# Attention and routed FFN on one core: the second norm, the routing steps and the projections' timetable moved by slots, and 66 extra products on TensorE between the last scores and the first expert tile

## The chip, the cores and the metric

The kernel runs on one core of one Trainium2 chip. The metric is the device time of one execution, in microseconds (us). Engines are named as in the profile: PE is TensorE, DVE is VectorE, ACT is ScalarE, POOL is GpSimd, SP is SyncE, which issues most DMAs.

## What is computed

Cut to what matters (B = 8 batches, 256 tokens of 256 channels, 16 heads of 16, 8 experts of 1024, two experts per token):

```python
x = x + xattn(layernorm(x), ctx, ctx, Wq, bq, Wk, bk, Wv, bv, Wo, bo)
#   softmax(q k^T / 4) v for each head, then out @ Wo.T + bo
x = x + ffn(layernorm(x), Wr, W1, b1, W2, b2)
#   probs = softmax(x @ Wr.T); the two largest per token, scaled to sum 1, weigh
#   gelu(x @ W1[e].T + b1[e]) @ W2[e].T + b2[e] of their experts
```

## The kernel before

**Attention in head slots.** The program of every engine is a loop over slots g from -36 to 151 (`FIRST` to `LATE` - 1). Slots 0 to 127 are the 8 x 16 heads. In slot g, PE writes the scores of head g to banks 0 or 1 (L462), DVE takes their row maxima (L921), 15 slots later PE writes the transposed scores with the maxima subtracted (L474), and ACT takes their exponential (L715). PE may start the scores of head g only when the maxima of head g-2 are taken. Every four heads PE multiplies by the values (L487), ACT copies (L721), PE turns (L495) and DVE divides by the sums (L947, L951). Everything else of a batch b is hung at a fixed offset: a step with the constant `S` is done in slot S + 16 b, on the engine that does it, at a fixed place among that slot's steps. An engine takes its instructions strictly in this order, so a step that has to wait holds up all behind it. I call g mod 16 the slot of the batch: offset 45 is slot 13.

**The second half of a batch.** After the output projection (PE L515, offsets 41 and 42), DVE adds the residual (`X1_ADD`, 43, L960), takes the second norm's statistics (`LN2`, 43 and 44, L902 to L913), POOL forms 1/sqrt (`ROOT2`, 44, L1137 and L1139), ACT normalizes both halves (`NORM2`, 45 and 46, L761) into `x_residual`, POOL splits the result into two fp16 parts (`SPLIT`, 47, L1195 and L1197). PE transposes (`ROWT`, 51, L583), ACT copies (`ROWT_OUT`, 52, L768), PE forms the router's logits (`LOGIT`, 54, L593 to L595), DVE picks the two experts (`TOP`, `HOT`, 55 to 57, L974 to L997), POOL raises e to the gap (`GAP_EXP`, 58, L1184), DVE forms the weights (59, 60), PE the ranks in each expert's list (`RANK`, 64, L602 to L606), DVE the row numbers (`PLACE`, 65 and 66, L1020 to L1033), and POOL writes the rows to their experts' lists in DRAM (`SCATTER`, 69 to 72, L1204).

**Expert weights.** 32 chunks are loaded to `weights_in`, ACT writes their high fp16 part (`W_HIGH`, slots 6 + 4 n, L779) and DVE the low part one slot later (`W_LOW`, L970).

**PSUM banks.** Bank 6 is used in turn by several transposes, banks 4 and 5 by the values; the ranks take bank 4, the logits bank 5 (`bank_uses`). Before a bank is written, PE waits for the read of what was written to it last.

**Expert tiles.** After slot 151 come 39 tiles of 128 routed rows. For each, PE transposes the rows (L626), multiplies by W1 (L642 to L644, into banks 0 to 3), ACT takes gelu (L800), DVE splits (L1051, L1053), PE multiplies by W2 (L669 to L671), DVE weighs (L1066, L1073), and POOL adds the rows to the output with an indirect DMA (L1213). The slots from 152 on are put into the tiles: `late(slot, t, k)` runs slot 152 + 4 t + k at the k-th place in tile t. The first 13 tiles need batches 0 to 4 alone, tile 13 and those after it need all (`BEFORE`, `NA`); two tables of tiles are made on DVE (`TABLE_A`, `TABLE_B`).

## Time and profile before

| | us |
|---|---|
| median of 3 runs (lowest, highest) | 518.18 (517.13, 518.29) |
| the profiled execution | 517.27 |
| its span, first to last instruction | 515.5 |
| busy: PE, DVE, ACT, POOL | 435.8, 350.6, 272.4, 183.6 |
| mean granted TensorE clock | 0.893 |

The span is 1.8 us shorter than the time of the same execution. PE is busy for 85% of the span, but its busy time is longer where its clock is low. A stretch of the trace is read with the granted clock beside the busy times; 1.00 is 2.4 GHz and 0.50 is 1.2 GHz.

### The profile page before, as it was taken

To read this page: it belongs to the slowest core of one execution; us is meant where nothing else is said; L and a number is where in the kernel's file an instruction comes from. 1 tells how busy PE (TensorE), PEld (TensorE's weight loads), DVE (VectorE), ACT (ScalarE), POOL (GpSimd) and SP (SyncE) were. 2 spreads that over 40 slices of the span, in tenths; PEclk is the share of its full clock that TensorE was granted. 3 is DMA by queue.
4 is the path that set the end of the run, shared out by engine and by line. 5 is a ranking of instruction groups with operands and counts; after the bars stand their busy time and mean duration, and the time that the engine had idled before them with its cause. 6 is when DMAs were issued, how large, how long until landed. Compare 5 with 4: busy or idle time off the path is not lost.

```text
span 515.5 us, 13873 instructions
## 1 busy us (share of the span) xinstructions
PE 435.8 (85%) x4602; PEld 322.8 (63%) x4602; DVE 350.6 (68%) x821; ACT 272.4 (53%) x657; POOL 183.6 (36%) x189
## 2 busy tenths in 40 slices
PE   7479899877858887949768599998999999999991
PEld 5334444443524453414357489888999999999990
DVE  2276987876867767676454648796677677677670
ACT  4244987964847574656524345444554554554540
POOL 4362141523536263424250343453232322322322
PEclk9785999996978999675759789999999999999996
DMA  6766877753936442424360133344323333233221
GB/s 212 203 189 184 231 212 217 188 181 93 260 120 171 119 147 62 147 64 145 102 213 1 12 86 55 75 101 97 56 46 53 55 50 50 54 48 52 46 32 22
DMA packets 49268, 57.37 MB, mean 111 GB/s; under 512 B 4912, under 2 KB 43952, under 8 KB 49072
## 3 DMA queue, kind: packets, MB, share of 16 engines
q1 hardware_dynamic: 42048, 46.91, 31.2%
q0 software_dynamic: 7152, 9.57, 11.2%
q8 instruction: 40, 0.66, 0.5%
q14 instruction: 28, 0.23, 0.2%
HBM read 37.06 MB, written 19.34 MB: 109 GB/s over the span
## 4 chain that ended last, share of the span: by engine, by line
PE 59%; DVE 16%; issue 8%; DMA 6%; ACT 4%; SPq 2%; POOL 2%; DVEq 1%; ACTq 0%; POOLq 0%
PE bank L515 6%; PE banks L642 6%; PE banks L644 6%; PE banks L643 6%; PE banks L462 5%; PE bank L487 5%; PE bank L505 5%; PE bank L669 5%; PE bank L670 5%; PE bank L671 5%; DVE expert_weights L970 3%; DVE maxima L921 3%; DMA out_x<-wqkv,area 2%; DVE stats L902 2%; PE bank L626 1%
## 5 line engine op out<-in xcount | busy, mean ns | idle before, releaser
L921 DVE TENSOR_REDUCE maxima<-banks 128x2 f32<-128x512 f32 x128 | 85.7, 684 | 47.0 <-PE banks L462 46.5
L1213 POOL DMA_INDIRECT out_x<-wqkv,area x39 | 62.1, 1592 | 144.7 <-DVE wqkv L1073 126.7
L715 ACT ACTIVATE area<-banks 128x512 f32<-128x512 f32 x128 | 75.7, 597 | 47.3 <-PE banks L474 45.7
L669 PE MATMUL bank<-expert_weights,area 128*128 x312 | 85.7, 275 | 5.9 <-DVE area L1053 5.7
L800 ACT ACTIVATE area<-banks,bias 128x128 f32<-128x128 f32 x312 | 85.7, 382 | 6.5 <-PE banks L644 1.4
L671 PE MATMUL bank<-expert_weights,area 128*128 x312 | 85.6, 274 | 0.0
L670 PE MATMUL bank<-expert_weights,area 128*128 x312 | 85.6, 274 | 0.0
L789 ACT ACTIVATE wqkv<-bank 128x512 f16<-128x512 f16 x39 | 23.3, 599 | 111.1 <-PE bank L626 111.1
L1051 DVE TENSOR_SCALAR area<-area 128x512 f16<-128x512 f32 x78 | 35.3, 453 | 49.5 <-ACT area L800 49.4
L462 PE MATMUL banks<-area,expert_weights 48*128 48x256 f16 x256 | 51.9, 296 | 15.7 <-DVE maxima L921 14.8
L642 PE MATMUL banks<-wqkv,area 128*128 128x128 f16 x320 | 56.9, 223 | 2.0 <-DVE area L1082 1.2
L643 PE MATMUL banks<-wqkv,area 128*128 128x128 f16 x320 | 57.0, 224 | 0.0
L644 PE MATMUL banks<-wqkv,area 128*128 128x128 f16 x320 | 57.0, 224 | 0.0
L1053 DVE SCALAR_TENSOR_TENSOR area<-area 128x512 f16<-128x512 f32 x78 | 54.8, 703 | 2.7
L970 DVE SCALAR_TENSOR_TENSOR expert_weights<-weights_in,expert_weights 128x1024 f16<-128x1024 f32 x32 | 42.8, 1339 | 18.8 <-ACT expert_weights L779 18.8
L474 PE MATMUL banks<-expert_weights,area 49*128 49x256 f16 x256 | 53.5, 300 | 0.7 <-ACT area L715 0.6
L642 PE MATMUL banks<-wqkv,weights_in 128*128 128x128 f16 x304 | 53.8, 223 | 0.2 <-issue 0.2
L643 PE MATMUL banks<-wqkv,weights_in 128*128 128x128 f16 x304 | 53.7, 223 | 0.0
L644 PE MATMUL banks<-wqkv,weights_in 128*128 128x128 f16 x304 | 53.7, 223 | 0.0
L462 PEld LDWEIGHTS banks<-area,expert_weights 48*128 48x128 f16 x256 | 14.5, 97 | 56.1 <-DVE maxima L921 35.1
L487 PE MATMUL bank<-area,expert_weights 128*32 128x256 f32 x512 | 41.6, 451 | 6.6 <-DVE logits L974 5.3
L505 PE MATMUL bank<-area,wqkv 128*128 128x256 f32 x128 | 42.3, 464 | 3.3 <-ACT area L738 1.7
(152 smaller groups left out, 912.1 us busy)
## 6 DMA issues: line engine op xcount, KB each, us to landing
weights_in<-in_w SPq DMA_DIRECT2D x32, 512.0 KB, 4.2
area<-routed_rows SPq DMA_DIRECT2D x39, 136.0 KB, 2.1
area<-k_parts SPq DMA_DIRECT2D x16, 192.0 KB, 3.9
expert_weights<-q_parts SPq DMA_DIRECT2D x16, 192.0 KB
x_in<-in_x SPq DMA_DIRECT2D x8, 256.0 KB, 3.8
area<-in_ctxT SPq DMA_DIRECT2D x8, 256.0 KB
...
```

The lines of the kernel that those rows point to most:

```text
L462: last = mm(S_b[h % 2][:, j, :], Qs[at, QSLOT[b], h // 2, j * P:(j + 1) * P], Ks[at, QSLOT[b], h // 2, :], start=True, stop=True)
L487: last = mm(O_b[quad % 2][32 * i:32 * (i + 1), :], Vs[:, b % VR, k, 4 * quad + i, :], Pe[:, (4 * quad + i) % PR, k, :], start=k == 0, stop ...
L505: last = mm(ps[:, c, :], w[:, k, c * P:(c + 1) * P], src[:, k, :], start=k == 0, stop=k == KC - 1)
L642: mm(ps, hi, xT[:, p, 2 * k, :], start=k == 0, stop=False)
L643: mm(ps, hi, xT[:, p, 2 * k + 1, :], start=False, stop=False)
L644: last = mm(ps, lo, xT[:, p, 2 * k, :], start=False, stop=k == KC - 1)
L669: mm(ps, hl[:, p, m, :], w_hi, start=m == 0, stop=False)
L670: mm(ps, hh[:, p, m, :], w_hi, start=False, stop=False)
L671: last = mm(ps, hh[:, p, m, :], w_lo, start=False, stop=m == MC - 1)
L715: A(Pe[:, h % PR, :, :], T_b[h % 2], ACT.Exp, scale=float(D) ** -0.5).then_inc(s_exp_done, 1)
L800: A(h32[:, m, :], up_b[t % 2][:, m, :], ACT.Gelu, bias=b1_s[:, ds(e * MC + m, 1)], scale=1 / (XS * WS)).then_inc(s_gelu_done, 1)
L921: V.tensor_reduce(mx[:, :].rearrange("p (i s h j) -> p i s h j", i=2, s=2, j=JT)[:, h // 8, h % 2, h % 8 // 2, :], S_b[h % 2], X, ALU.max) ...
```

## The change

Four things are changed; instructions of attention and of the tiles stay as they are.

1. **Offsets.** `ROOT2` goes from 44 to 46, `NORM2` from 45 and 46 to 48 and 49, `SPLIT` from 47 to 56, `ROWT` from 51 to 63, `LOGIT` from 54 to 68, the weights from 59 to 73, `RANK` from 64 to 74, `PLACE` from 65 to 75, `SCATTER` from 69 to 77. Batches 5 to 7 have some of these steps up to 10 slots sooner than that (the `..._SOONER` tuples). The late slots end three later. Weight chunks are loaded one slot later.
2. **Buffers.** The second norm is written over its own input `x1`, no longer to `x_residual`. So NORM2 waits for the store of x1 to the output, and the next X1_ADD waits for SPLIT. The load of the next residual waits for X1_ADD only and moves from offset 33 to 29. The logits move from bank 5 to bank 6.
3. **Tables on ACT.** In slots before 152 the exponential of the gap is taken on ACT. In slot 150 ACT takes the gelu of one column, which nobody reads, so the gelu table is loaded there.
4. **Extra products.** From slot 130 to 151 PE multiplies three times a 128x128 by a 128x256 fp16 tile into bank 0 at the end of each slot: 22 x 3 = 66 products, which nobody reads.

```diff
-FIRST, LATE, LAST = -36, H * (B - 1) + 40, H * (B - 1) + 73
+FIRST, LATE, LAST = -36, H * (B - 1) + 40, H * (B - 1) + 76
...
-RES_IN, RES_BIAS = 33, 41
-LN2, ROOT2, NORM2, SPLIT = (43, 44), 44, (45, 46), 47
-ROWT, ROWT_OUT, LOGIT, TOP, HOT, GAP_EXP = 51, 52, 54, (55, 56), 57, 58
-WEIGHT, RANK, PLACE, SCATTER = (59, 60), 64, (65, 66), (69, 70, 71, 72)
+RES_IN, RES_BIAS = 29, 41
+LN2, ROOT2, NORM2, SPLIT = (43, 44), 46, (48, 49), 56
+SPLIT_SOONER = (0, 0, 0, 0, 0, 4, 6, 6)
+ROWT, ROWT_OUT, LOGIT, TOP, HOT, GAP_EXP = 63, 64, 68, (69, 70), 71, 72
+WEIGHT, RANK, PLACE, SCATTER = (73, 74), 74, (75, 76), (77, 78, 79, 80)
+ROWT_SOONER, CHOICE_SOONER, PLACE_SOONER = (0, 0, 0, 0, 0, 7, 10, 9), (0, 0, 0, 0, 0, 6, 6, 6), (0, 0, 0, 0, 0, 7, 0, 5)
...
-W_LOAD = [-30, -29] + [g - 6 for g in W_HIGH[2:-2]] + [H * (B - 1) + 28, H * (B - 1) + 29]
+W_LOAD = [-30, -29] + [g - 5 for g in W_HIGH[2:-2]] + [H * (B - 1) + 28, H * (B - 1) + 29]
...
-        xn2 = x_res
+        xn2 = x1
...
-                     ("rowT", 6, ROWT, s_rowT_read, 1, 1), ("logit", 5, LOGIT, s_logit_read, 1, 1), ("rank", 4, RANK, s_rank_read, 1, 1),
+                     ("rowT", 6, ROWT, s_rowT_read, 1, 1), ("logit", 6, LOGIT, s_logit_read, 1, 1), ("rank", 4, RANK, s_rank_read, 1, 1),
...
-                        sp.wait_ge(s_row_parts, b)
+                        sp.wait_ge(s_x1_read, b)
...
+                if g == H * B + 2:
+                    pe.wait_ge(s_max_done, H * B)
+                    pe.wait_ge(s_w_high, 1)
...
+                if H * B + 2 <= g < LATE:
+                    for n in range(3):
+                        mm(bank[0][:, 0:2 * P], Wx[:, 0, 0:P], Wx[:, 0, 0:2 * P], start=True, stop=True)
...
                         act.wait_ge(s_rstd2, b + 1)
+                        act.wait_ge(s_x1_out, 16 * (b + 1))
...
+                if g < LATE and (b := batch_at(g, GAP_EXP, sooner=CHOICE_SOONER)) is not None:
+                    act.wait_ge(s_gap, b + 1)
+                    if b > 0:
+                        act.wait_ge(s_pair_weight, b)
+                    A(eg[:, :], gap[:, :], ACT.Exp).then_inc(s_exp_gap, 1)
+                if g == LATE - 2:
+                    act.wait_ge(s_minus_half, 1)
+                    A(gelu_ready[:, :], minus_half[:, 0:1], ACT.Gelu).then_inc(s_gelu_table, 1)
...
-                        dve.wait_ge(s_x1_out, 16 * b)
-                        dve.wait_ge(s_xn2_done, 2 * b)
+                        dve.wait_ge(s_row_parts, b)
```

**How instructions move.** On ACT, around the second norm of batch 1 (`x_attended,minus_mean_rstd,rstd` is NORM2; `area<-banks` the exponential of a head; `expert_weights<-weights_in` W_HIGH; `values_sums` the copy after a product by the values). Before:

```order
L721 ACTIVATE values_sums<-bank 128x256
L761 ACTIVATE x_residual<-x_attended,minus_mean_rstd,rstd 128x256
L715 ACTIVATE area<-banks 128x512
L761 ACTIVATE x_residual<-x_attended,minus_mean_rstd,rstd 128x256
L779 ACTIVATE expert_weights<-weights_in 128x1024
L715 ACTIVATE area<-banks 128x512
L700 ACTIVATE q_or_k<-bank,bias_qkv 128x256 x2
```

After:

```order
L733 ACTIVATE values_sums<-bank 128x256
L727 ACTIVATE area<-banks 128x512
L800 ACTIVATE expert_weights<-weights_in 128x1024
L727 ACTIVATE area<-banks 128x512
L712 ACTIVATE q_or_k<-bank,bias_qkv 128x256 x2
L727 ACTIVATE area<-banks 128x512
L774 ACTIVATE x_attended<-x_attended,minus_mean_rstd,rstd 128x256
L781 ACTIVATE x_attended_T<-bank 128x1024
L727 ACTIVATE area<-banks 128x512
```

NORM2 stood ahead of the next exponential and of W_HIGH; now both, and the copies of the projection, stand ahead of it.

On PE, around the ranks of batch 0 (`both_hot`; 32x256 x8 are products by the values, 128x256 x2 the scores of a head). Before:

```order
L495 MATMUL bank<-ident,values_sums 128x128 x2
L462 MATMUL banks<-area,expert_weights 128x256 x2
L474 MATMUL banks<-expert_weights,area 128x256 x2
L602 MATMUL bank<-both_hot,strict_tri 128x8
L603 MATMUL bank<-both_hot,strict_tri 128x8
L604 MATMUL bank<-both_hot,ones 128x8
L605 MATMUL bank<-both_hot,ones 128x8
L606 MATMUL bank<-both_hot,ones 128x8
L487 MATMUL bank<-area,expert_weights 32x256 x8
```

After:

```order
L521 MATMUL bank<-wo,area 128x256 x2
L611 MATMUL bank<-both_hot,strict_tri 128x8
L612 MATMUL bank<-both_hot,strict_tri 128x8
L613 MATMUL bank<-both_hot,ones 128x8
L614 MATMUL bank<-both_hot,ones 128x8
L615 MATMUL bank<-both_hot,ones 128x8
L468 MATMUL banks<-area,expert_weights 128x256 x2
L480 MATMUL banks<-expert_weights,area 128x256 x2
L540 MATMUL bank<-ident,x_in 128x128 x4
L501 MATMUL bank<-ident,values_sums 128x128 x2
L468 MATMUL banks<-area,expert_weights 128x256 x2
L480 MATMUL banks<-expert_weights,area 128x256 x2
```

The ranks leave slot 0, where the third product by the values was just being turned, and stand in slot 10, behind the second half of the output projection.

On PE in the last slots, with the extra products (L621). Before:

```order
L515 MATMUL bank<-wo,area 128x256 x2
L474 MATMUL banks<-expert_weights,area 128x256 x2
L495 MATMUL bank<-ident,values_sums 128x128 x2
L474 MATMUL banks<-expert_weights,area 128x256 x2
L487 MATMUL bank<-area,expert_weights 32x256 x8
L474 MATMUL banks<-expert_weights,area 128x256 x4
```

After:

```order
L621 MATMUL banks<-expert_weights 128x256 x3
L480 MATMUL banks<-expert_weights,area 128x256 x2
L501 MATMUL bank<-ident,values_sums 128x128 x2
L621 MATMUL banks<-expert_weights 128x256 x3
L480 MATMUL banks<-expert_weights,area 128x256 x2
L493 MATMUL bank<-area,expert_weights 32x256 x8
L621 MATMUL banks<-expert_weights 128x256 x3
L480 MATMUL banks<-expert_weights,area 128x256 x2
L621 MATMUL banks<-expert_weights 128x256 x3
```

Three extra products now stand between the work of any two slots.

## Rows read from the trace of the kernel before

**Rows 1.** Busy time by batch; columns: PE, PEld, DVE, ACT, POOL, PEclk, DMA, GB/s
```profile
67.20:91.50 24.30, 22.90 (x201) 12.01 (x190) 19.85 (x42) 19.38 (x39) 9.13 (x12) 1.00 0.67 198
91.50:117.30 25.80, 19.95 (x177) 10.87 (x175) 21.56 (x60) 19.73 (x38) 10.30 (x13) 0.96 0.66 185
117.30:149.40 32.10, 24.74 (x203) 13.29 (x203) 23.08 (x65) 20.10 (x38) 14.09 (x17) 0.87 0.58 166
149.40:179.10 29.70, 25.39 (x202) 13.45 (x203) 21.08 (x64) 16.96 (x33) 11.47 (x14) 0.83 0.54 153
179.10:203.30 24.20, 19.43 (x192) 10.39 (x193) 17.87 (x55) 15.91 (x33) 12.39 (x14) 1.00 0.38 111
203.30:226.90 23.60, 19.06 (x171) 8.77 (x172) 16.60 (x53) 12.99 (x27) 8.58 (x10) 0.73 0.35 114
```

**Rows 2.** The timeline around the end of batch 3, four engines
```profile
111.58 0.16 DVE L913 TENSOR_SCALAR rstd<-mean_var 128x2 f32<-128x2 f32 x1
...
112.81 0.60 ACT L761 ACTIVATE x_residual<-x_attended,minus_mean_rstd,rstd 128x256 f32<-128x256 f32 x1 [2.84 <-POOL minus_mean_rstd L1139]
...
115.36 2.01 DVE L970 SCALAR_TENSOR_TENSOR expert_weights<-weights_in,expert_weights 128x1024 f16<-128x1024 f32 x1 [1.46 <-ACT expert_weights L779]
...
118.78 0.29 DVE L951 TENSOR_TENSOR area<-bank,one_by_sum 128x128 f32<-128x128 f32 x1
...
119.12 0.19 PE L602 MATMUL bank<-both_hot,strict_tri 128*128 128x8 bf16 x1 [4.78 <-DVE area L951]
```

**Rows 3.** Waits from 67 to 229 us: total us, times, longest
```profile
ACT x_residual L761 <- POOL minus_mean_rstd L1139: 16.3, 6, 3.3
...
PE bank L602 <- DVE area L951: 11.2, 4, 4.8
...
PE bank L487 <- DVE logits L974: 5.3, 5, 1.3
```

**Rows 4.** Fourteen slots of batch 3 without such a wait; columns as Rows 1
```profile
93.20:113.20 20.00, 17.25 (x163) 9.58 (x161) 17.25 (x52) 14.63 (x28) 6.22 (x9) 1.00 0.82 231
```

**Rows 5.** The chain of waits through slot 11 of batch 3, DVE's long slot
```profile
107.21 0.69 DVE x_attended L960
107.92 0.75 DVE stats L902 x2
108.67 1.13 DVE expert_weights L970
110.19 0.68 DVE maxima L921
```

**Rows 6.** From the last scores to the tiles; columns as Rows 1
```profile
226.90:258.00 31.10, 23.54 (x164) 10.27 (x163) 17.43 (x60) 18.22 (x33) 10.86 (x12) 0.61 0.34 103
258.00:264.60 6.60, 2.92 (x26) 2.49 (x27) 4.13 (x12) 2.95 (x4) 2.61 (x4) 0.50 0.78 277
264.60:276.60 12.00, 10.74 (x112) 9.99 (x113) 2.53 (x3) 3.77 (x9) 3.92 (x3) 0.69 0.24 78
276.60:300.10 23.50, 15.97 (x170) 13.56 (x167) 16.42 (x45) 7.22 (x24) 6.26 (x7) 0.78 0.11 24
300.10:354.90 54.80, 51.12 (x705) 47.32 (x703) 42.15 (x101) 25.99 (x82) 24.93 (x18) 1.00 0.38 81
354.90:493.00 138.10, 138.10 (x1900) 131.17 (x1901) 102.10 (x173) 69.47 (x225) 38.74 (x25) 1.00 0.31 52
```

**Rows 7.** The timeline of PE and ACT at the waits of that stretch
```profile
231.40 0.19 PE L602 MATMUL bank<-both_hot,strict_tri 128*128 128x8 bf16 x1 [3.27 <-DVE area L951]
...
254.83 0.60 ACT L761 ACTIVATE x_residual<-x_attended,minus_mean_rstd,rstd 128x256 f32<-128x256 f32 x1 [1.82 <-POOL minus_mean_rstd L1139]
...
274.01 1.28 ACT L800 ACT_TABLE_LOAD   x1 [0.25 <-issue]
...
285.85 0.60 ACT L761 ACTIVATE x_residual<-x_attended,minus_mean_rstd,rstd 128x256 f32<-128x256 f32 x1 [6.81 <-POOL minus_mean_rstd L1139]
```

**Rows 8.** PE by line and shape, 226.9 to 258.0 us: busy, mean ns
```profile
L474 PE MATMUL banks<-expert_weights,area 49*128 49x256 f16 x31 | 7.3, 363 | 0.0
```

More of the change, by code:

```diff
@@ L51 @@
 BEFORE, NA = 5, 13
-TABLE_A, TABLE_B = [H * (BEFORE - 1) + PLACE[1] + 1 + i for i in range(4)], [H * (B - 1) + PLACE[1] + 1 + i for i in range(4)]
+TABLE_A, TABLE_B = [H * (BEFORE - 1) + PLACE[1] + 1 + i for i in range(4)], [H * (B - 1) + PLACE[1] - PLACE_SOONER[-1] + 1 + i for i in range(4)]
 PR, VR, XB, ROUTE = 8, 4, 6, 11
@@ L246, in head_at, with batch_at @@
             return divmod(g - lag, H) if 0 <= g - lag < H * B else None
-        def batch_at(g, offset, own=None, whose=0):
+        def batch_at(g, offset, own=None, whose=0, sooner=None):
             if own is not None and g in (own, offset + H * whose):
                 return whose if g == own else None
+            if sooner is not None:
+                return next((b for b in range(B) if offset + H * b - sooner[b] == g), None)
             b, rest = divmod(g - offset, H)
@@ L283, in cross_attention_moe @@
             for b in range(B):
[L284 removed]
+                slot = first_use.get(name, at) if b == 0 else at + H * b - sooner.get(name, [0] * B)[b]
                 bank_log.append((slot, name, b, no if slot < LATE else 7, read, per * b + plus))
@@ L574, in slot @@
                     last.then_inc(s_bo_mm, 1)
-                if (b := batch_at(g, ROWT)) is not None:
+                if (b := batch_at(g, ROWT, sooner=ROWT_SOONER)) is not None:
                     if before := bank_read_before("rowT", b):
@@ L584, in slot @@
                     last.then_inc(s_rowT_mm, 1)
-                if (b := batch_at(g, LOGIT)) is not None:
+                if (b := batch_at(g, LOGIT, sooner=CHOICE_SOONER)) is not None:
                     if before := bank_read_before("logit", b):
@@ L596, in slot @@
                     last.then_inc(s_logit_mm, 1)
-                if (b := batch_at(g, RANK)) is not None:
+                if (b := batch_at(g, RANK, sooner=PLACE_SOONER)) is not None:
                     if before := bank_read_before("rank", b):
@@ L971, in slot @@
                                            op0=ALU.mult, op1=ALU.subtract).then_inc(s_w_low, 1)
-                if (b := batch_at(g, TOP[0])) is not None:
+                if (b := batch_at(g, TOP[0], sooner=CHOICE_SOONER)) is not None:
                     dve.wait_ge(s_logit_mm, b + 1)
@@ L978, in slot @@
                     last.then_inc(s_route_steps, 1)
-                if (b := batch_at(g, TOP[1])) is not None:
+                if (b := batch_at(g, TOP[1], sooner=CHOICE_SOONER)) is not None:
                     dve.wait_ge(s_route_steps, ROUTE * b + 1)
@@ L986, in slot @@
                     V.tensor_tensor(gap[:, :], top[:, :, 1], top[:, :, 0], ALU.subtract).then_inc(s_gap, 1)
-                if (b := batch_at(g, HOT)) is not None:
+                if (b := batch_at(g, HOT, sooner=CHOICE_SOONER)) is not None:
                     dve.wait_ge(s_route_steps, ROUTE * b + 2)
@@ L997, in slot @@
                     V.tensor_tensor(both[:, :, :], hot[:, :, 0, :], hot[:, :, 1, :], ALU.add).then_inc(s_both_hot, 1)
-                if (b := batch_at(g, WEIGHT[0])) is not None:
+                if (b := batch_at(g, WEIGHT[0], sooner=CHOICE_SOONER)) is not None:
                     dve.wait_ge(s_exp_gap, b + 1)
@@ L1004, in slot @@
                     V.tensor_tensor(wt[:, :, 1], wt[:, :, 0], eg[:, :], ALU.mult).then_inc(s_pair_weight, 1)
-                if (b := batch_at(g, WEIGHT[1])) is not None:
+                if (b := batch_at(g, WEIGHT[1], sooner=CHOICE_SOONER)) is not None:
                     rows = rows_b[b % 2]
@@ L1014, in slot @@
                     V.tensor_copy(rows[:, :, R_ID].bitcast(i32), tok[:, b * JT:(b + 1) * JT]).then_inc(s_route_steps, 1)
-                if (b := batch_at(g, PLACE[0])) is not None:
+                if (b := batch_at(g, PLACE[0], sooner=PLACE_SOONER)) is not None:
                     dve.wait_ge(s_rank_mm, b + 1)
@@ L1023, in slot @@
                     V.tensor_tensor(base[:, :], ps[:, JT * E:(JT + 1) * E], base[:, :], ALU.add).then_inc(s_rank_read, 1)
-                if (b := batch_at(g, PLACE[1])) is not None:
+                if (b := batch_at(g, PLACE[1], sooner=PLACE_SOONER)) is not None:
                     V.tensor_tensor(hp[:, :, :, :], hot[:, :, :, :],
@@ L1178, in slot @@
                                     ALU.add).then_inc(s_res_ready, 1)
-                if (b := batch_at(g, GAP_EXP)) is not None:
+                if g >= LATE and (b := batch_at(g, GAP_EXP, sooner=CHOICE_SOONER)) is not None:
                     pool.wait_ge(s_gap, b + 1)
                     pool.wait_ge(s_euler, 1)
-                    if b > 0:
-                        pool.wait_ge(s_pair_weight, b)
+                    pool.wait_ge(s_pair_weight, b)
                     G.tensor_tensor(eg[:, :], euler[:, :], gap[:, :], ALU.pow).then_inc(s_exp_gap, 1)
@@ L1187, in slot @@
                     inverse_root(rstd2, shift2, b, s_rooted2, s_rstd2)
-                if (b := batch_at(g, SPLIT)) is not None:
+                if (b := batch_at(g, SPLIT, sooner=SPLIT_SOONER)) is not None:
                     pool.wait_ge(s_xn2_done, 2 * (b + 1))
@@ L1198, in slot @@
                 for k in range(2 * JT):
-                    if (b := batch_at(g, SCATTER[k])) is not None:
+                    if (b := batch_at(g, SCATTER[k], sooner=PLACE_SOONER)) is not None:
                         if k == 0:
```

9 lines of the change are left out of this document (5 added, 4 removed).

## Prediction

> **What bounds the kernel now.** I read the busy times by batch first, then the chain of waits, then the timeline where the chain changes engine. Rows 1 cut attention at the first maxima of each batch (2 to 7). A batch of sixteen heads takes from 23.6 to 32.1 us though the work of batches 3, 4 and 5 is nearly the same, and in none of them is an engine busy throughout: DVE, the fullest, is busy 21.56 of 25.8 and 23.08 of 32.1 us [rows 1]. So attention is bound by waits between engines. [rows 2] show the costly one. DVE gives the variance at 111.58. ACT, which takes its instructions in order, has stood 2.84 us for POOL's 1/sqrt (L761), with the next exponential and W_HIGH (L779) behind it. DVE's L970 waits 1.46 us for that W_HIGH and takes 2.01 us; only behind it stands the division L951 (118.78) that frees bank 4, and the ranks on PE (L602) wait for that bank, 4.78 us, with scores and values queued behind them. The wait of L761 falls 6 times between 67 and 229 us, that of L602 four times (11.2 us), a third, of L487 for the logits in bank 5, five times (5.3 us) [rows 3]. The clock adds to it: batches 4 and 5, which begin or end with such a hole, were granted 0.87 and 0.83 of full speed, batches 2 and 6 the whole of it [rows 1].
>
> Behind the last scores nothing is full either. From 226.9 us (last maxima) to 258.0 (last product by the values) the clock is 0.61; tile 0 begins at 264.6, tile 2 at 276.6, tile 4 at 300.1, tile 13 at 354.9, and the 25 tiles from 13 to 38 take 138.1 us, 5.52 each, with PE busy throughout [rows 6]. There, and there only, PE is the bound.
>
> **The change part by part.**
>
> *Attention, batches 2 to 7.* NORM2 goes to slots 0 and 1, three slots behind the variance, ROOT2 waits two slots: L761's wait goes, and with it the late W_HIGH and L970. RANK goes to slot 10, where bank 4 was read in slot 8: L602's wait goes. LOGIT goes to bank 6 and slot 4: L487's wait goes. What is late next is DVE itself: slot 11, with X1_ADD, the statistics and a W_LOW, holds it from 107.21 to the next maxima at 110.19, 3.0 us, and with its own maxima 3.6 [rows 5]. That stays; the weights (0.5 us) leave it and PLACE (0.3) comes in. What a batch is worth without the three waits I take from fourteen slots of batch 3 that have neither of the first two: 20.0 us at full clock [rows 4], 20.0 x 16 / 14 = 22.9. I use it for batches 3, 4 and 5: 25.8 + 32.1 + 29.7 - 3 x 22.9 = 18.9 us gained. It can't be much less, since DVE is busy 17.25 of those 20.0. Batch 2 has the wait of L761 and a late L970 but no ranks: 2.8 of its 24.3 us. Batch 6 never had the long hole; a wait for the logits and a shorter one for the ranks, 2.1 of 24.2. Batch 7 begins at the low clock (0.73): 1.6 of 23.6 [rows 1]. Sum 25.4 us.
>
> Against it stand new waits. In slot 12 PE's product by the values needs bank 4, which PLACE now reads at the end of DVE's long slot 11. Before, PE could work on through slots 12 and 13 (some 2.7 us) and then wait; now it waits first. Where those slots also hold projections (batches 4 and 5) that costs about 0.6 us each, in the lighter ones nothing. ROOT2 stands behind the first scatter (1.3 us) on POOL, and NORM2 behind the store of x1, so ACT may still wait some 0.5 us in each of six batches. Together 4 us, between 0 and 12 (half of L761's old wait, 16.3 us [rows 3], again). I take 21 us for attention, between 13 and 29.
>
> On the moved SPLIT: L970 took 2.01 us in [rows 2] while POOL split its rows, against 1.13 in [rows 5]. The Trainium skill (SBUF — State Buffer, the port pair that DVE and GpSimd share) says that a DVE instruction with two SBUF inputs and a POOL instruction lock each other out for their whole length. The rows agree. SPLIT moves from behind the W_LOW of slot 15 to behind that of slot 7; by that rule the 0.9 us would be paid in slot 7 instead, and the sum would stay as it is, or lose 5 us in six batches if it is paid twice.
>
> *Slots 128 to 144, 31.1 us.* Two waits go: the ranks of batch 4, 3.27 us, and NORM2 of batch 6 ahead of the last exponential, 1.82 us [rows 7], 5.1 together. The extra products are new. The nearest row is L474, also fp16 by 256 columns: 31 in 7.3 us, 0.235 each at a clock of 0.61 [rows 8], so about 0.21 at the low and 0.11 at the full clock if they go as the columns do. 45 of the 66 fall in these slots: 5 us at the full, 9.5 us at the low clock. PE is busy 23.5 of 31.1 us there [rows 6], so 5.1 + 2.5 us of holes can take half of them. What they can give is the clock: 23.5 us of work at 0.61 would be some 16 at 1.00. Bounds: all at full clock, 31.1 - 5.1 - 7.5 + 3 = 21.5 us; all at the low clock, 31.1 - 5.1 + 9.5 = 35.5. The stretch before it, batch 7, still has DVE's long slot, behind which PE waits and the clock was low (0.73 [rows 1]), so I expect the low clock at the start and the full one later, nearer the middle: 27 us, 4 gained.
>
> From 258.0 to 264.6, tile 0 waits for its rows, which are loaded behind the 1 MB of b2 (`area<-in_b`), and that is loaded behind the last product by the values. None of it is changed: 6.6 us again. The last 21 products are hidden there, if PE isn't late.
>
> *Tiles 0 to 4, 35.5 us.* NORM2 of batch 7 moves from tile 1 to tile 2. Before, ACT stood 6.81 us for it in the middle of tile 1's gelu [rows 7], PE behind it, and the clock fell to 0.78 [rows 6]. Tiles 2 to 4 took 23.5 us; two tiles at 5.52 and some 0.5 of logits make 11.5. The table load (1.28 us [rows 7]) leaves the path to the first gelu. Tiles 0 to 2 took 12.0 us at a mean clock of 0.69, that is, 0.62 of the time at the low clock; PE, busy 10.74 us [rows 6], would do the part done there in half the time, some 3 us less, so 9 us at the full clock. I take 22 of 35.5, 13.5 gained, between 9 and 15.
>
> The Trainium skill (ScalarE: Activation LUTs, What ACT_TABLE_LOAD costs) adds a drain of 1.38 us to each load, 2.66 in all. By the row the gain is 1.3 us, by the page it would be 1.4 us more; no run here shows the drain apart.
>
> *Tiles 4 to 38.* The routing of batches 6 and 7 moves about one tile back, but takes the same instructions. Tiles 4 to 13 took 54.8 us, 5.1 more than 9 x 5.52; I leave that. Tile 13 needs all scatters, now about 7 us later; they had more than 10 us to spare. 0, between -2 and +3.
>
> **Sum.** 21 + 4 + 13.5 = 38.5 us. The profiled execution took 517.3, so 478.8; the median is 0.9 higher, so about 479.
>
> **The rivals.**
>
> *All of it comes and the clock stays full* from the last scores on: 29 + 9.5 + 15 = 53.5 us, 464. Against it: the clock was 0.50 from 258.0 on although PE had dense stretches before. The Trainium skill (TensorE: Matmul & The Clock Gate, HAM oscillation) has idle gaps lower the clock and steady products raise it; if that were all, the extra products would give this time.
>
> *The wait moves.* ACT still waits for POOL and PE for PLACE: attention gains 10 instead of 21, the rest 2 + 12. 494. For it: DVE is busy 84% of batch 3 [rows 1], so any lateness of it is passed on.
>
> *The extra products don't lift the clock.* 66 at 0.21 are 14 us in PE's queue, with nobody served: slots 128 to 144 take 35.5 us instead of 27, tiles 0 to 4 2.5 more: 479 + 11 = 490.
>
> *Slower than before: ROOT2 behind the scatters.* POOL's four scatters of an earlier batch stand in slots 13 to 0, ROOT2 in 14. If PLACE is late, ROOT2, NORM2, the copy for ROWT on ACT and then the maxima's turn in bank 6 on PE all wait for it. Four scatters are 5.2 us; in all of eight batches that is 42 us against a gain of 38.5: 521. It decides where ACT's wait for POOL at the new NORM2 is over 5 us on the mean (it was 16.3 / 6 = 2.7 [rows 3]). Against it: PLACE ends in slot 12, and only one scatter stands ahead of ROOT2.
>
> *The change does nothing of the kind*: the holes are made by the DVE alone, and the waits shift to it. Then batches 4 and 5 would stay near 30 us. Batch 6, with the same order and 24.2 us, speaks against it; it is within the last but two.
>
> **How the numbers follow.** Forecast 479: 0.52. Full gain, 464: 0.13. The wait moves, 494: 0.17. Clock stays low, 490: 0.14. Slower, 521: 0.04. The forecast's own range is 468 to 490; to hold 8 in 10 it reaches from 463 to 496. What a measurement can tell from no change is 0.3%, 1.6 us. Faster 0.95, same 0.01, slower 0.04.
>
> **What would show it.** In the profile after: batches 3 to 5 near 23 us, clock above 0.95; no wait over 1 us of NORM2 for POOL, none of the ranks for L951's line; a new wait of the values' product for PLACE in slot 12. From the last maxima to the last product by the values some 27 us, the products near 0.11 each; tiles 0 to 4 in 22 us, without a wait of ACT for POOL. I'm wrong if a batch stays above 26 us, if the products take 0.2 each to the end, or if tiles 4 to 13 take over 58 us.

## The result and the profile after it

The changed kernel takes 495.21 us (median of 4 runs, 492.91 to 496.12), the kernel before 518.23 (517.13 to 518.7): ratio 0.955, interval 0.951 to 0.959. That is 23.0 us gained where I forecast 39, at the slow edge of the range. Here and below the ratios leave out disturbed executions and the medians do not, so that a ratio may be a few tenths of a per cent off the quotient of two medians. The profiled execution has a span of 494.1 us against 515.5.

The busy times by batch, cut at the same kinds of events as [rows 1] and [rows 6] (first maxima of batches 2 to 7, then last maxima, last product by the values, tile 0, tile 5, tile 13; tile 5 began at 307.1 us before; columns PE, PEld, DVE, ACT, POOL, PEclk, DMA, GB/s):

```profile
67.70:89.20 21.50, 21.13 (x192) 11.15 (x186) 18.98 (x43) 18.50 (x37) 7.06 (x10) 1.00 0.74 225
89.20:110.20 21.00, 20.56 (x183) 11.39 (x186) 19.39 (x42) 18.47 (x38) 9.12 (x12) 1.00 0.85 230
110.20:137.50 27.30, 24.21 (x211) 13.12 (x203) 22.74 (x64) 19.57 (x40) 11.80 (x15) 0.87 0.65 194
137.50:164.20 26.70, 23.58 (x199) 12.80 (x195) 21.77 (x63) 18.01 (x38) 12.36 (x15) 0.87 0.60 170
164.20:187.10 22.90, 20.38 (x195) 11.05 (x199) 17.71 (x54) 15.13 (x32) 10.20 (x12) 0.90 0.35 106
187.10:208.00 20.90, 16.57 (x161) 7.41 (x161) 16.65 (x53) 13.22 (x28) 6.71 (x8) 0.83 0.38 122
...
208.00:236.50 28.50, 26.96 (x223) 13.34 (x222) 15.02 (x56) 18.69 (x34) 9.81 (x12) 0.79 0.38 118
236.50:249.20 12.70, 6.04 (x43) 4.44 (x43) 7.86 (x32) 4.90 (x8) 7.48 (x8) 0.67 0.55 163
249.20:285.90 36.70, 29.09 (x363) 26.23 (x361) 18.05 (x47) 13.59 (x40) 9.80 (x10) 0.88 0.15 39
285.90:332.60 46.70, 45.52 (x634) 42.41 (x631) 39.98 (x101) 22.19 (x72) 24.34 (x17) 1.00 0.43 97
```

Batches 2 to 7 fall from 159.7 to 140.3 us: 19.4 gained, forecast 21. But the gain lies elsewhere: batch 2 is as I said (21.5), batches 3 and 7 are faster (21.0 and 20.9, where I said 22.9 and 22.0), batch 6 is slower (22.9 for 22.1), and batches 4 and 5 stay at 27.3 and 26.7, where I said 22.9 and 0.6 for the new wait. Slots 128 to 144 gain 2.6. From the last product by the values to tile 0 it is 12.7 instead of 6.6 us: 6.1 lost. From tile 0 to tile 5 it is 36.7 instead of 42.5. Four readings follow that split.

*The waits of [rows 3]* (67 to 208 us; total, times, longest). Those three lines are gone: NORM2 (now L774), the ranks (L611) and the values' product for the logits no longer stand among the waits of ACT and PE. In their place:

```profile
PE bank L493 <- DVE next_row L1043: 10.7, 4, 2.9
```

*Slot 12 of batch 4*, PE and DVE:

```profile
128.83 1.51 PE L493 MATMUL bank<-area,expert_weights 128*32 128x256 f32 x12 [2.86 <-DVE next_row L1043]
...
125.89 0.68 DVE L980 TENSOR_TENSOR x_attended<-bank,x_residual 128x512 f32<-128x512 f32 x1
...
127.28 1.21 DVE L990 SCALAR_TENSOR_TENSOR expert_weights<-weights_in,expert_weights 128x1024 f16<-128x1024 f32 x1
128.40 0.17 DVE L1040 TENSOR_TENSOR rank_row<-bank,next_row 128x16 f32<-128x16 f32 x1
128.60 0.17 DVE L1043 TENSOR_TENSOR next_row<-bank,next_row 128x8 f32<-128x8 f32 x1
```

PLACE needs 0.4 us of DVE, but stands behind X1_ADD, the statistics and W_LOW; the product by the values waits 2.86 us for bank 4. PE is granted the low level (1.2 GHz, not 2.4) from 128.1 to 134.9 us and, at the same wait of the next batch, from 155.4 to 162.2.

*The road to tile 0*, POOL, SP and PE:

```profile
238.23 0.97 POOL L1223 DMA_INDIRECT routed_rows<-rows,pair_row  x1 [0.30 <-issue]
242.96 0.61 POOL L1214 CAST rows<-x_attended 128x512 f16<-128x512 f32 x1 [3.76 <-DMA routed_rows<-rows,pair_row]
...
236.54 0.33 SPq L411 DMA_DIRECT2D area<-in_b  x1
244.29 5.96 SPq L428 DMA_DIRECT2D area<-routed_rows  x6
...
244.91 1.01 PE L592 MATMUL bank<-ident,rows 128*128 128x128 f16 x8 [4.85 <-issue]
```

The last scatter of batch 4 goes out at 238.23 and lands before 242.96. Until then SPLIT of batch 6 (L1214) may not overwrite the rows buffer. ROWT (L592) on PE waits 4.85 us for SPLIT, with OT of batch 7 (the transpose of its attention output) behind it in the queue. And SP may not load tile 0's rows (L428), though b2 (L411) was issued at 236.54.

*NORM2 of batch 7*, ACT, SP and PE:

```profile
275.61 0.60 ACT L774 ACTIVATE x_attended<-x_attended,minus_mean_rstd,rstd 128x256 f32<-128x256 f32 x1 [6.85 <-DMA out_x<-x_attended]
...
272.58 0.34 SPq L428 DMA_DIRECT2D area<-routed_rows  x1
272.97 0.60 SPq L400 DMA_DIRECT2D out_x<-x_attended  x1
...
278.18 0.36 PE L681 MATMUL bank<-expert_weights,area 128*128 x1 [5.26 <-DVE area L1073]
```

ACT stands 6.85 us there as it stood 6.81 in [rows 7], now for a DMA. NORM2 writes over x1, so it waits for the store of x1; SP issues that (L400) at 272.97 behind the load of tile 6's rows, and that load waits until tile 0's addition to the output has landed. PE's hole of 5.26 us stands between tile 4 (272.5) and tile 5 (285.9).

### The profile page after: what moved, and what is told of

Read it like the earlier page. It is cut to its first block, busy times and chain, and to the rows that moved or that the text cites. A ratio compares the mean times of both kernels' runs of the same rounds, so it can differ in the third digit from the quotient of the medians.

```text
span 494.1 us, 14015 instructions
## 1 busy us (share of the span) xinstructions
PE 434.4 (88%) x4668; PEld 323.8 (66%) x4668; DVE 348.5 (71%) x821; ACT 270.8 (55%) x664; POOL 178.6 (36%) x183
## 3 DMA queue, kind: packets, MB, share of 16 engines
q0 software_dynamic: 7152, 9.57, 11.6%
## 4 chain that ended last, share of the span: by engine, by line
PE 62%; DVE 14%; DMA 8%; issue 7%; ACT 3%; SPq 2%; POOL 1%; DVEq 1%; POOLq 0%; ACTq 0%
PE bank L511 7%; PE banks L468 6%; PE banks L654 5%; PE banks L655 5%; PE bank L493 5%; PE banks L656 5%; PE bank L681 5%; PE bank L682 5%; PE bank L683 5%; PE bank L521 4%; DMA out_x<-wqkv,area 4%; DVE maxima L942 3%; DVE expert_weights L990 3%; PE bank L638 1%; PE banks L480 1%
## 5 line engine op out<-in xcount | busy, mean ns | idle before, releaser
L810 ACT ACTIVATE wqkv<-bank 128x512 f16<-128x512 f16 x39 | 23.3, 598 | 103.5 <-PE bank L638 103.5
L1223 POOL DMA_INDIRECT routed_rows<-rows,pair_row x32 | 35.1, 1096 | 63.4 <-DVE pair_row L1053 56.7
L654 PE MATMUL banks<-wqkv,area 128*128 128x128 f16 x320 | 56.3, 222 | 1.2 <-ACT wqkv L810 0.8
L655 PE MATMUL banks<-wqkv,area 128*128 128x128 f16 x320 | 56.3, 222 | 0.0
L656 PE MATMUL banks<-wqkv,area 128*128 128x128 f16 x320 | 56.3, 222 | 0.0
L654 PE MATMUL banks<-wqkv,weights_in 128*128 128x128 f16 x304 | 51.9, 219 | 0.0
L655 PE MATMUL banks<-wqkv,weights_in 128*128 128x128 f16 x304 | 51.9, 219 | 0.0
L656 PE MATMUL banks<-wqkv,weights_in 128*128 128x128 f16 x304 | 51.9, 219 | 0.0
L990 DVE SCALAR_TENSOR_TENSOR expert_weights<-weights_in,expert_weights 128x1024 f16<-128x1024 f32 x32 | 40.5, 1267 | 15.1 <-ACT expert_weights L800 15.0
L493 PE MATMUL bank<-area,expert_weights 128*32 128x256 f32 x512 | 39.5, 432 | 11.8 <-DVE next_row L1043 11.8
```

The lines of the kernel that those rows point to most:

```text
L493: last = mm(O_b[quad % 2][32 * i:32 * (i + 1), :], Vs[:, b % VR, k, 4 * quad + i, :], Pe[:, (4 * quad + i) % PR, k, :], start=k == 0, stop ...
L654: mm(ps, hi, xT[:, p, 2 * k, :], start=k == 0, stop=False)
L655: mm(ps, hi, xT[:, p, 2 * k + 1, :], start=False, stop=False)
L656: last = mm(ps, lo, xT[:, p, 2 * k, :], start=False, stop=k == KC - 1)
```

## The experiments

The beginning, up to the first maxima of batch 2, varied from 65.8 to 70.2 us between kernels that do the same there. So beside the ratio I give the **rest**, the profiled span behind that point: 448.3 us before, 426.4 for the changed kernel. It comes from one execution each. In four kernels that do the same up to the last maxima (the changed one, and below the one with the store sooner, the one without extra products and the one with twice as many) batches 2 to 7 took 140.3, 143.2, 143.2 and 139.9 us. So a difference of some 3 us between two rests shows nothing by itself. Most of it is batch 7 (20.9 to 24.3 us).

**The ranks one slot sooner.** PLACE gets ahead of DVE's long slot. The second line leaves batches 5 to 7 where they were.

```
-WEIGHT, RANK, PLACE, SCATTER = (73, 74), 74, (75, 76), (77, 78, 79, 80)
+WEIGHT, RANK, PLACE, SCATTER = (73, 74), 73, (74, 75), (76, 77, 78, 79)
...
-ROWT_SOONER, CHOICE_SOONER, PLACE_SOONER = (0, 0, 0, 0, 0, 7, 10, 9), (0, 0, 0, 0, 0, 6, 6, 6), (0, 0, 0, 0, 0, 7, 0, 5)
+ROWT_SOONER, CHOICE_SOONER, PLACE_SOONER = (0, 0, 0, 0, 0, 7, 10, 9), (0, 0, 0, 0, 0, 6, 6, 6), (0, 0, 0, 0, 0, 6, -1, 4)
```

> The changed kernel with one edit: for batches 0 to 4 the ranks stand one slot sooner (slot 9 of the batch, not 10), and so do PLACE and SCATTER, so PLACE's read of bank 4 stands ahead of DVE's long slot 11. Theory: the product by the values in slot 12 waits for that read (2.86, 2.86, 2.06 and 2.87 us in batches 4 to 7 of the changed kernel) and PE's idle time lets the clock fall (128.1 to 134.9, 155.4 to 162.2), so batches 4 and 5 (27.3 and 26.7 us) fall to about 23.5 and the time by 6 to 9 us, from 495 to 487. Rival: the long slot of DVE bounds these batches by itself, and PE would wait for maxima instead: the gap moves to the scores in slot 14 with 2 us, and the time falls by less than 2 us.

484.81 us, ratio 0.934 (0.928 to 0.941), rest 419.0. Batches 4 and 5:

```profile
109.20:132.50 23.30, 21.62 (x210) 12.03 (x203) 22.38 (x64) 19.40 (x40) 10.66 (x13) 1.00 0.73 220
132.50:155.50 23.00, 21.21 (x203) 11.70 (x195) 21.60 (x63) 18.15 (x38) 12.78 (x16) 1.00 0.66 198
```

The wait of L493 is gone, the clock is full, and both batches stand near the 22.9 of the forecast. The cause is shown: one slot of PLACE costs batches 4 and 5 together 7.7 us, and the rest 7.4.

**The store of x1 of batch 7 in the slot of its addition**, ahead of the rows on SP.

```
-                if (b := batch_at(g, X1_STORE)) is not None:
+                if (b := batch_at(g, X1_STORE, H * (B - 1) + X1_ADD, B - 1)) is not None:
```

> The changed kernel with one edit: SP issues the store of the last batch's x1 in slot 155, ahead of the load of tile 6's rows, not in slot 156 behind it. Theory: in the changed kernel the second norm of batch 7, which is written over x1, waits 6.85 us for that store, which SP issues at 272.97 us only, because the load of tile 6's rows ahead of it waits for the first addition to the output. With the store near 263 us the wait goes, tiles 0 to 5 (36.7 us) take about 31, and the time falls by 5 to 6 us. Rival: ACT would wait for 1/sqrt or PE for another step instead, and less than 2 us are gained.

488.11 us, ratio 0.937 (0.928 to 0.946), rest 417.1. ACT and SP, and tiles 0 to 5:

```profile
261.79 0.40 SPq L400 DMA_DIRECT2D out_x<-x_attended  x1
...
267.76 0.60 ACT L774 ACTIVATE x_attended<-x_attended,minus_mean_rstd,rstd 128x256 f32<-128x256 f32 x1
...
250.20:277.90 27.70, 25.66 (x363) 23.75 (x362) 17.91 (x47) 13.59 (x40) 9.77 (x10) 1.00 0.20 51
```

ACT no longer waits and the clock is full through the tiles: 9.0 us less than 36.7. That is more than the wait itself. PE's hole of 5.26 us had also cost the clock, low from 278.2 to 281.7 us. But the edit doesn't earn all of it: in the changed kernel the clock was low up to 254.4 us, 5.2 us into the tiles, and here it was full from their start, with no edit ahead of them that would explain it. The kernel with twice the products, which also starts its tiles at the full clock and still has the hole, takes 34.1 us (below); against that the store gives 6.4.

**The routing of batch 4 sooner**, so that its scatters land before tile 0 wants them.

```
-ROWT_SOONER, CHOICE_SOONER, PLACE_SOONER = (0, 0, 0, 0, 0, 7, 10, 9), (0, 0, 0, 0, 0, 6, 6, 6), (0, 0, 0, 0, 0, 7, 0, 5)
+ROWT_SOONER, CHOICE_SOONER, PLACE_SOONER = (0, 0, 0, 0, 5, 7, 10, 9), (0, 0, 0, 0, 8, 6, 6, 6), (0, 0, 0, 0, 8, 7, 0, 5)
```

> The changed kernel with one edit: batch 4's transposes, choice, ranks, row numbers and scatters stand 5 to 8 slots sooner (scatters in slots 133 to 136, about where they stood before the change, not 141 to 144). Theory: SPLIT of batch 6 and the rows of tile 0 both wait until the scatters of batch 4 have landed (242.9 us in the changed kernel, the last product by the values having ended at 236.5), and PE stands 4.85 us for SPLIT. With the scatters sooner that wait goes, and from the last product by the values to tile 0 it takes 7 us and not 12.7: the time falls by 5 to 6 us. Rival: the rows are held by the load of b2 or by PE's own extra products, and less than 2 us are gained.

491.4 us, ratio 0.947 (0.942 to 0.953), rest 422.5. The wait of 4.85 us is gone, but from the last product by the values to tile 0 it is still 11.6 us. DVE, PE and SP:

```profile
237.81 0.15 DVE L910 TENSOR_TENSOR tiles_done<-tile_jump,tiles_f 1x8 f32<-1x8 f32 x1
...
238.62 0.17 PE L611 MATMUL bank<-both_hot,strict_tri 128*128 128x8 bf16 x1 [3.31 <-DVE both_hot L1017]
...
232.69 0.33 SPq L411 DMA_DIRECT2D area<-in_b  x1
238.92 6.12 SPq L428 DMA_DIRECT2D area<-routed_rows  x6
```

Two others were nearly as late: the first table of tiles, whose last step (L910) releases SP's rows, and HOT of batch 5 on DVE, for which the ranks wait 3.31 us on PE.

**The same, with the first table eight slots sooner** (`TABLE_A` on DVE in slots 133 to 136).

```
-TABLE_A, ... = [H * (BEFORE - 1) + PLACE[1] + 1 + i for i in range(4)], ...
+TABLE_A, ... = [H * (BEFORE - 1) + PLACE[1] - 8 + 1 + i for i in range(4)], ...
```

> The changed kernel with the routing of batch 4 sooner, as in e3_batch4_sooner (ROWT 5, choice and places 8 slots), and the four steps of the first table on DVE 8 slots sooner as well (slots 133 to 136 instead of 141 to 144). In e3 the table's last step came at 237.9 us behind a late W_LOW, and the rows of tile 0 were issued at 238.92, 6.2 us behind the load of b2. If the table was what held tile 0 there, the rows are issued within 1 us of b2, from the last product by the values to tile 0 it is 7 us instead of 11.6, and the time is 3 to 5 us below e3 (491.4), ratio 0.94. If the scatters or the load of b2 hold tile 0, it stays near 11.6 us and the time at 0.947.

491.56 us, ratio 0.948 (0.941 to 0.955); no different from the last by the times. Its profiled run has a rest of 418.5, 4.0 less, and takes 8.9 us to tile 0 instead of 11.6; SP loads the rows at 238.77, 1.8 us behind b2. So the table had held SP, but the times don't show a gain that I could claim. PE, just before tile 0:

```profile
PE bank L611 <- DVE both_hot L1017: 2.3, 1, 2.3
```

**The extra products left out**, with the wait ahead of them.

```
-                if g == H * B + 2:
-                    pe.wait_ge(s_max_done, H * B)
-                    pe.wait_ge(s_w_high, 1)
...
-                if H * B + 2 <= g < LATE:
-                    for n in range(3):
-                        mm(bank[0][:, 0:2 * P], Wx[:, 0, 0:P], Wx[:, 0, 0:2 * P], start=True, stop=True)
```

> The changed kernel without its 66 extra products and without the wait ahead of them; the rest is as it was. Theory: in the changed kernel the clock was full from 220.2 to 240.7 us, where it was low before the change, and the products cost 0.14 us each at the full clock. Without them the clock stays low from 203 us to the tiles, slots 128 to 144 take 30 to 32 us and not 28.5, and the time rises by 1 to 4 us. Rival: the products only fill PE's queue, and without them slots 128 to 144 take 25 us: the time falls by 3 to 5 us.

497.1 us, ratio 0.958 (0.951 to 0.965), rest 426.5 against 426.4: no difference. The rest hides two that cancel. Attention, where there are no extra products in either kernel, took 2.9 us longer in this execution, and the way from the last maxima to tile 0 was 2.0 us shorter (39.3 us instead of 41.2, below). The kernel with the store sooner, which has the three products and the same attention time as this one (143.2 us), took 37.5 us for it. So one execution each can't show a gain or a loss of this size.

**The extra products alone, in the kernel before.**

```
+                if g == H * B + 2:
+                    pe.wait_ge(s_max_done, H * B)
+                    pe.wait_ge(s_w_high, 1)
...
+                if H * B + 2 <= g < LATE:
+                    for n in range(3):
+                        mm(bank[0][:, 0:2 * P], Wx[:, 0, 0:P], Wx[:, 0, 0:2 * P], start=True, stop=True)
```

> The kernel before with the extra products alone: three 128x256 products a slot on PE from slot 130 to the last slot, written to bank 0, which nobody reads (LAST and all routing as before). If they are worth what the comparison of the changed kernel with and without them showed (498 against 496 us of profiled time, some 2 us), the stretch from the last maxima to tile 0 (31.1 + 6.6 us) shortens by 1 to 3 us and the ratio is 0.995, hardly measurable. If they raise the clock of the whole tail, as the prediction had it (27 of 31.1 us there, and tiles 0 to 2 nearer 9 than 12 us), 4 to 8 us: 0.987. If they only take PE's time at the low clock, 2 to 5 us slower: 1.007.

519.26 us against 518.06, ratio 1.0005 (0.9968 to 1.0042). The stretch of the first two lines of [rows 6], with the products:

```profile
229.60:259.90 30.30, 25.74 (x207) 12.55 (x207) 17.01 (x59) 18.02 (x33) 10.02 (x11) 0.77 0.33 106
259.90:267.50 7.60, 4.49 (x51) 3.57 (x52) 5.05 (x13) 3.05 (x5) 3.59 (x4) 0.99 0.66 247
```

The clock does rise, from 0.61 to 0.77 and from 0.50 to 0.99. The 37.7 us become 37.9.

**Six products a slot instead of three**, in the changed kernel (`range(3)` to `range(6)`).

> The changed kernel with six extra products a slot instead of three. By the rows three take 0.49 us at the full and 0.82 at the low clock, so 22 slots hold 11 to 18 us more of PE's time. If PE's idle time in the tail (holes of 4.85 us ahead of ROWT, 5 to 6 us before tile 0) takes half, it is 4 to 8 us slower than the changed kernel: 500 us, ratio 0.965. If they fill only idle time and lift the clock further, 494, ratio 0.953.

495.53 us, ratio 0.958 (0.953 to 0.962): within the error of the changed kernel, and less loss than I expected. The two stretches from the last maxima to tile 0 and on to tile 5, with three, none and six products:

```profile
208.00:249.20 41.20, 33.00 (x265) 17.78 (x264) 22.88 (x87) 23.59 (x42) 17.28 (x19) 0.75 0.43 132
249.20:285.90 36.70, 29.09 (x363) 26.23 (x361) 18.05 (x47) 13.59 (x40) 9.80 (x10) 0.88 0.15 39
```

```profile
212.70:252.00 39.30, 25.19 (x198) 12.34 (x197) 22.77 (x87) 23.45 (x41) 18.85 (x19) 0.67 0.44 137
252.00:288.60 36.60, 28.96 (x361) 26.16 (x362) 18.10 (x47) 13.59 (x40) 9.90 (x10) 0.88 0.16 40
```

```profile
205.70:250.50 44.80, 38.65 (x332) 24.12 (x331) 23.23 (x87) 23.98 (x42) 18.22 (x19) 0.82 0.39 124
250.50:284.60 34.10, 26.86 (x363) 24.10 (x360) 17.84 (x47) 13.55 (x40) 9.57 (x10) 0.95 0.14 38
```

None, three, six: clock 0.67, 0.75, 0.82, PE busy 25.2, 33.0, 38.7 us, and the way to tile 0 39.3, 41.2, 44.8. More products go with a higher clock and more of PE's time, and the way isn't shorter. That three cost more than none isn't shown, since with them it has also been 37.5 us (at 0.86, with the store sooner). Part of what six cost comes back in the tiles, which start at the full level.

**Which of the moved steps made the holes of the kernel before?** In it, NORM2 (with ROOT2 and SPLIT) two slots later alone, and the ranks two slots later alone.

```
-LN2, ROOT2, NORM2, SPLIT = (43, 44), 44, (45, 46), 47
+LN2, ROOT2, NORM2, SPLIT = (43, 44), 46, (47, 48), 49
```

> The kernel before with one thing changed: ROOT2 in slot 46, NORM2 in (47, 48) and SPLIT in 49 instead of 44, (45, 46), 47. If the early NORM2 in ACT's order made the long holes, its wait for POOL falls from 16.3 us in 6 to under 4 us, the wait of the ranks for bank 4 from 11.2 us in 4 to about 5, batches 3, 4 and 5 go from 25.8, 32.1 and 29.7 to about 24, 27 and 26.5 us, and the time falls by 8 to 12 us (ratio 0.98). If DVE alone makes the holes, the batches stay within 1.5 us of what they were and the ratio is 1.00. Tile 1's wait of ACT for POOL (6.81 us) should shrink in either case, since NORM2 of batch 7 goes two slots back: up to 4 us more.

```
-WEIGHT, RANK, PLACE, SCATTER = (59, 60), 64, (65, 66), (69, 70, 71, 72)
+WEIGHT, RANK, PLACE, SCATTER = (59, 60), 66, (67, 68), (69, 70, 71, 72)
```

> The kernel before with RANK in slot 66 and PLACE in (67, 68) instead of 64 and (65, 66), two slots behind the product by the values and the late division. If the ranks' place is the costly part, their wait for bank 4 (11.2 us in 4) falls under 3 us and batches 4 and 5 (32.1, 29.7) lose 3 us each: ratio 0.985. If the late division holds whatever comes next (scores, values), the hole stays at another line of PE: batches within 1 us, ratio 1.00. My theory of the prediction counts both parts as one chain, so I expect this alone to give less than the other one: 2 to 5 us.

NORM2 later: 513.17 us, ratio 0.987 (0.983 to 0.992), rest 441.0. The ranks later: 505.37, ratio 0.978 (0.970 to 0.985), rest 433.9. I had them the wrong way round. With NORM2 later its own wait is gone, but PE still waits 2.85 us for the division, as DVE has maxima, W_LOW (1.21 us at 143.21), one more maxima and the statistics ahead of it, one behind the other:

```profile
144.94 0.74 DVE L902 BATCH_NORM_STATS2 stats<-x_in 128x6 f32<-128x256 f32 x2
...
145.82 0.29 DVE L951 TENSOR_TENSOR area<-bank,one_by_sum 128x128 f32<-128x128 f32 x1
...
146.17 0.18 PE L602 MATMUL bank<-both_hot,strict_tri 128*128 128x8 bf16 x1 [2.85 <-DVE area L951]
```

With the ranks later, NORM2 still waits as long as in [rows 3] and the division is no earlier (1.5 us behind the first maxima of batch 4 in both), yet nobody on PE waits for it. Batches 4 and 5 take 27.4 and 24.0 us at full clock:

```profile
ACT x_residual L761 <- POOL minus_mean_rstd L1139: 16.6, 6, 3.4
...
119.90:147.30 27.40, 22.46 (x205) 12.38 (x204) 23.14 (x65) 20.10 (x39) 14.61 (x17) 1.00 0.67 194
147.30:171.30 24.00, 19.71 (x180) 11.02 (x179) 21.16 (x63) 16.70 (x33) 12.23 (x14) 1.00 0.66 189
```

So here ACT's wait (16.6 us in all) is cheap, as PE has other work, and PE's wait (11.2 us) is dear, as the low clock comes with it.

**All edits together**: the ranks, the store, batch 4 and the table (seven slots there).

> The changed kernel with all single edits at once: RANK and PLACE one slot sooner (e1), the store of x1 of batch 7 in the slot of its addition (e2), routing of batch 4 and the first table sooner (e3 and the table). If the three waits are independent, the gains add up: attention as in e1 (batches 4 and 5 near 23 us), 7 us from the last product by the values to tile 0, 27.5 us for tiles 0 to 5; from 494.1 us of span less 9, 8 and 7: about 470, ratio 0.907. If one gives way to another (the tail is held by DVE's steps or by the low clock), 478, ratio 0.92.

476.74 us (471.48 to 483.78), ratio 0.912 (0.904 to 0.919), rest 409.4. With all three gains the rest would be 426.4 - 7.4 - 9.3 - 7.9 = 401.8; 7.6 are missing. Tiles 0 to 5 keep their gain (27.7 us), batches 4 and 5 theirs (23.3, 23.0). The times of this kernel spread more than the others', and the profiled execution (478.83 us) is 7.4 above the fastest. So I look at the kernel below with batch 5 sooner, whose rest is 405.9: 4.1 are missing there, little more than the 3 us by which two rests differ anyway. From the last maxima to tile 0, first that kernel, then batch 4 and the table alone:

```profile
203.20:239.90 36.70, 33.36 (x242) 16.28 (x241) 22.06 (x79) 21.41 (x38) 13.20 (x16) 0.73 0.44 143
```

```profile
210.60:245.80 35.20, 30.05 (x243) 15.09 (x243) 22.93 (x80) 21.73 (x40) 16.11 (x17) 0.83 0.48 160
```

With one wait less it takes 1.5 us longer, at a clock of 0.73 for 0.83, and PE is busy 33.36 of 36.7 us: with the holes gone, PE's own work at the granted clock fills most of it. Why the clock was lower there stays open; this execution (477.89 us) was also the slowest of its kernel's six. Two kernels go on from this one: the choice of experts of batch 5 two slots sooner (`CHOICE_SOONER` 8 instead of 6 for that batch), and the extra products left out.

> The kernel of e10_all_and_table with the choice of experts of batch 5 two slots sooner (LOGIT, the maxima, HOT, GAP_EXP, WEIGHT). In e10 and e9 PE waits 2.31 us for HOT of batch 5 (L1017, behind a W_LOW of 1.22 and L1011) ahead of the ranks, and ROWT of batch 6, OT of batch 7 and tile 0's transposes stand behind them in PE's order. If that is what holds tile 0 now, the wait goes, from the last product by the values to tile 0 it is 7 to 8 us instead of 9.9, and the time is 2 us below e10: 474.7, ratio 0.907. If the rows of tile 0 (b2 ahead of them) hold it, it stays at 9.9 and the ratio at 0.912.

> The kernel of e10_all_and_table (476.7 us) without the extra products and the wait ahead of them. There the holes of the tail are the shortest (none over 2.4 us). If the products' use is to keep the clock up in the holes, the low stretches come back at 223 to 258 and it is 2 to 5 us slower than e10 (ratio 0.918). If with short holes PE's own work holds the clock, or PE is not what ends last there, it is the same within 1 us or up to 2 us faster (0.908 to 0.912).

Batch 5 sooner: 474.51 us, ratio 0.915 (0.910 to 0.919), rest 405.9; the wait of 2.3 us is gone and it is 7.4 us to tile 0 instead of 9.9, but 2 us can't be told from none by these times. Without the products: 474.17 us, ratio 0.916 (0.911 to 0.921), rest 406.9. The stretch to tile 0 and the one to tile 5 without them:

```profile
201.30:235.30 34.00, 24.11 (x177) 10.82 (x177) 22.25 (x79) 20.93 (x39) 13.44 (x16) 0.65 0.50 163
235.30:265.70 30.40, 28.30 (x360) 26.19 (x361) 20.19 (x49) 13.59 (x40) 12.42 (x12) 0.88 0.14 38
```

Against the kernel with batch 5 sooner it is 2.7 us less to tile 0 at a lower clock and 2.6 more in the tiles (30.4 for 27.8): again no difference. PE is busy 9.3 us less there for 2.7 us of time, so its own work isn't all that ends last in that stretch. All three beat the changed kernel by about 20 us.

## Why the prediction was right or wrong

**The holes of attention go: right.** Three waits of 16.3, 11.2 and 5.3 us are gone, and no wait of ACT for POOL takes their place, where I had set aside 0.5 us a batch. The 22.9 us of a batch without them held for batches 4 and 5 once PLACE was out of the way (23.3 and 23.0). Batch 3 came out at 21.0; the fourteen slots of [rows 4], from which I had the 22.9, still held a wait for the logits of 1.3 us.

**"In slot 12 PE's product by the values needs bank 4 ... about 0.6 us each": mis-sized.** I had the wait and its place, and priced it as what was left after other work. The wait is 2.86 us, PE has nothing else in order before it, and the low clock follows. Batches 4 and 5 are 8.2 us over 2 x 22.9, where 1.2 was allowed; the run with the ranks sooner takes 7.7 out of them. The prediction named "a batch above 26 us" as a sign of being wrong, and both are. That the sum for attention (19.4 for 21) still came close is in part luck: 5.4 us elsewhere made up for most of the 7.0 lost here.

**The order of causes: half wrong.** I put the late division down to ACT's wait for POOL and its late W_LOW. With NORM2 out of the way PE's longest wait for the division falls from 4.78 to 2.85 us only; what is left is DVE's own queue. For the forecast it made no difference, since the change moves both, and in batches 2 to 7 the two single moves gain 6.1 and 11.3 us, together 17.4 of the 19.4.

**Slots 128 to 144: 28.5 us for 27, right in size, but not by the clock.** The gain is the two waits. Without the products the same stretch takes 26.5 us at 0.76, so most of the rise from 0.61 to 0.79 came with the waits gone and not by the products. What they add lies within the spread of one execution to another: with them it took 28.5 us in the changed kernel, but 25.1 at 0.93 in the one with the store sooner, which is the same up to there. By the Trainium skill (TensorE: Matmul & The Clock Gate, What's actually happening) the clock is low by default and activity raises it. The trace agrees with the products alone in the kernel before (0.61 to 0.77), yet the rival with the full clock (464 us) fell, since the time is set by PE's in-order waits and PE's own time for the products. Their price was right. Six at the full and three at the low clock:

```profile
239.24 0.81 PE L621 MATMUL banks<-expert_weights 128*128 128x256 f16 x6
...
245.71 0.85 PE L621 MATMUL banks<-expert_weights 128*128 128x256 f16 x3
```

One alone takes 0.27 and 0.42 us, so each further one 0.11 and 0.21, as I had it.

**"None of it is changed: 6.6 us again": wrong.** 12.7 us. I had looked only at b2. Batch 4's PLACE and scatters move back as all do (its column of `PLACE_SOONER` is 0), the scatters from slots 133 to 136 to slots 141 to 144; with them go the rows buffer for batch 6, ROWT and OT behind it, and tile 0's rows. I saw this load for tile 13 and not for tile 0. Behind the scatters three more were nearly as late, found only when the scatters were gone: the table, HOT of batch 5, PE's order.

**Tiles 0 to 4: 13.5 us forecast, 5.8 measured up to tile 5.** Tile 4 began 23.3 us behind tile 0, close to the 22 forecast, but only since the new hole fell behind it: from tile 4 to tile 5 it is 13.4 us instead of 7.0. The step that failed is that NORM2 is late only for POOL. "NORM2 behind the store of x1 ... 0.5 us" was counted for attention, where the store goes out in the next slot; in the tiles it is in SP's queue behind the rows of tile 6. With the store sooner the stretch takes 27.7 us, and 42.5 - 13.5 is 29.0: the size was right once the wait was gone and the tiles began at the full clock.

**The table of gelu: right.** The load is off the path:

```profile
245.96 1.02 ACT L781 ACTIVATE x_attended_T<-bank 128x1024 f16<-128x1024 f16 x1 [7.50 <-PE bank L592]
247.00 1.28 ACT L789 ACT_TABLE_LOAD   x1
248.29 0.20 ACT L789 ACTIVATE gelu_ready<-minus_half 128x1 f32<-128x1 f32 x1
```

It begins 0.02 us behind the instruction before and the next follows at once. The Trainium skill (ScalarE: Activation LUTs, What ACT_TABLE_LOAD costs) adds a drain of 1.38 us; it is not seen on either side here.

**Tiles 4 to 38: right behind tile 5.** From tile 5 to tile 13 it is 46.7 us against 47.8, and the rest of the tiles 0.9 more than before. But with the hole of batch 7's NORM2 tiles 4 to 13 took 60.1 us, over the 58 that the prediction named as a sign of being wrong.

**The rivals.** "The wait moves" named half of the cause: PE waits for PLACE, but ACT's 6.85 us are for a DMA and not for POOL. Its time (494) fits, its parts don't: attention gained 19.4 and not 10, and the loss is in the tail. Of 38.5 us forecast for the profiled execution 21.4 came. The 17.1 missing are 1.6 in attention (slot 12 cost 7.0 more than I had allowed, the rest was 5.4 better), 1.4 in slots 128 to 144, 6.1 ahead of tile 0, 7.7 in tiles 0 to 5, and 0.3 elsewhere. The extra products, the fourth part of the change, are worth nothing that four comparisons of times could measure, for or against: with and without them in the changed kernel, alone in the kernel before, doubled, and left out where the holes are small.
